# Windowed attention with sinks: which engine scales which four heads, and the order of VectorE's work in a tile step

## The chip, the cores and the metric

One core of a Trainium2 chip. The time is the device time of one execution in microseconds; the kernel before was run three times and the median is taken. The profile is of one further execution, taken by the hardware profiler.

## The reference, cut to what matters

The whole program is a chain of four attention layers and their feed-forward layers on 2 x 1024 tokens of 128 channels. The change touches one of them, attention over a window of 128 keys plus 4 sink keys, 8 heads of 16 channels:

```python
scores = jnp.einsum('bhtd,bhsd->bhts', q, k) * SCALE   # q, k with rotary embedding
qp = jnp.einsum('bhtd,hd->bht', q[..., :3], head_dirs)
kp = jnp.einsum('bhsd,hd->bhs', k[..., :3], head_dirs)
scores = scores + head_scales[None, :, None, None] * (qp[..., :, None] * kp[..., None, :])
allowed = (j <= i) & ((j < SINKS) | (j >= i - WINDOW + 1))
scores = jnp.where(allowed[None, None, :, :], scores, -jnp.inf)
attn = jax.nn.softmax(scores, axis=-1)
out = jnp.einsum('bhts,bhsd->bhtd', attn, v)
out = out.transpose(0, 2, 1, 3).reshape(B, T, C)
return out @ Wo                                        # added to the residual x
```

The program layer-normalises x before this, and adds the result to x.

## The kernel before

The stage is the class `Sinks`. Its work is cut into 16 tiles of 128 queries (8 for each of 2 sequences). A tile u has 8 heads; heads 0 to 3 are its first half (q = 0), heads 4 to 7 its second (q = 1), and each half is two pairs g of heads. A tile's scores are 8 heads of 256 keys (its own block and the one before) and 4 sinks. The buffers `s_prob`, `s_max`, `s_sum` and `s_inv` have two places, used by even and odd tiles.

Each engine has its own hand-written list, in program order, and semaphores are all that ties the lists together. The five lists run through `for u in range(16)`. In step u:

- **TensorE** (`tensor`, loop at L2213): `transposes(u)` turns the four pairs of scaled probabilities (L2168, 16 transposes; pairs 0 and 1 wait for `probs_ready[0]`, pairs 2 and 3 for `probs_ready[1]`) and the sink columns (L2174); `output(u - 1)` (L2203) waits for ScalarE's copy of the turned sinks of tile u (L2284); `sink_scores(u + 2)` (L2153) waits for `out_used`, the residual update of tile u - 1; `scores(u + 2)` (L2140) waits, pair by pair, for `scores_read` of tile u + 1; `values(u, q)` (L2188, L2193) ends the step.
- **ScalarE** (`scalar`): copies of pairs 0 and 1 from PSUM (L2270), exponentials of the first half of tile u + 1 (L2263), copies of pairs 2 and 3, copy of the turned sinks (L2284), exponentials of the second half of tile u + 1 (L2263), copy of the weighted values (L2293).
- **VectorE** (`vector`, loop at L2423): `normalised(u)` is reciprocal (L2384), four scalings (L2390) and the sinks' scaling (L2391) of the first half; `inverse(u)` is the reciprocal of the second half (L2397); `masked(u + 1, q)` adds the mask to two pairs' scores out of PSUM (L2372, "evicts" them), takes the maximum (L2377) and negates it (L2379); `update` adds the output to the residual (L2402); `sinks(u + 2)` adds the mask to the sink scores (L2362).
- **GpSimd** (`gpsimd`): the second half's scaling, sinks (L2066) and the 1024 columns (L2068), after `inverse(u)`; and the layer norm's power (L2058) after tiles 1 and 5.

The query, key and value projections of the next 512 tokens are spread over the steps as "turns" (`slot(u, n)`): the turns q and q_swapped fall in steps 0, 3 and 7, k and k_swapped in steps 1, 4 and 8, x and value in the first of these and the one after. VectorE's part of a turn is `rotate` (L2329, L2331, L2334, L2338), after TensorE's projection (L2114). Steps 1 and 5 end with `stats` (layer norm statistics), steps 2 and 6 hold `normalise` (L2316). The loop of VectorE before:

```python
for u in range(TILES):
    normalised(u)
    slot(u - 1, 2)
    inverse(u)
    if u in self.NORM_AT:
        normalise(self.NORM_AT[u])
    if u + 1 < TILES:
        masked(u + 1, 0)
    slot(u, 0)
```

Of the kernel before, what the change touches and what calls it, by code (L numbers as in the profile page):

```python
# [20 lines left out]
ALU = mybir.AluOpType  # L21
# [7 lines left out]
TILES = TOKENS // P  # L29
# [86 lines left out]
def spread(ap, n):  # L116

    return ap.unsqueeze(2).broadcast_to([ap.shape[0], ap.shape[1], n])
# [64 lines left out]
class Moe:  # L183
# [61 lines left out]
    def gpsimd(self, pool):  # L245
        K, S, nc = self.K, self.S, self.K.nc
        chain = Chain(pool, K.s_pool)
        chain.at(K.pool_steps)
        pool.wait_ge(S.var_ready, 1)
        chain(nc.gpsimd.memset(K.m_half, -0.5))  # L250
        chain.settle()
        for b in range(BATCH):
            at = slice(b * M_TILES, (b + 1) * M_TILES)
            pool.wait_ge(S.var_ready, b + 1)
            chain(nc.gpsimd.tensor_tensor(K.m_rstd[:, at], K.m_var[:, at], K.m_half, ALU.pow))
            chain.settle()
            chain(nc.gpsimd.tensor_tensor(K.m_r1sq[:, at], K.m_rstd[:, at], K.m_rstd[:, at], ALU.mult))
            chain.settle()
            chain(nc.gpsimd.tensor_tensor(K.m_var2[:, at], K.m_r1sq[:, at], K.m_moments[:, at, 1], ALU.mult))
            chain.settle()  # L260
            alone(K, pool)
            chain(nc.gpsimd.tensor_scalar(K.m_r1sq[:, at], K.m_var2[:, at], EPS, 1.0, ALU.add, ALU.mult))
            chain.settle()
            nc.gpsimd.tensor_tensor(K.m_rstd2[:, at], K.m_r1sq[:, at], K.m_half, ALU.pow).then_inc(S.rstd_ready, 1)
            pool.wait_ge(S.rstd_ready, b + 1)
        for b in range(BATCH):
            pool.wait_ge(S.pos_ready, b + 1)
            pool.wait_ge(K.s_cleared, 16 * BATCH)
            for t in range(M_TILES):
                for k in range(2):  # L270
                    nc.gpsimd.indirect_dma_start(K.d_slots[b], bass.IndirectOffsetOnAxis(K.m_pos[:, b, k, t:t + 1], 0),
                                                 K.m_rows[:, b * M_TILES + t, :], None).then_inc(self.scattered[b], 16)
        for b in range(BATCH - self.hand_over):
            self.gather(pool, b)
        K.pool_steps = chain.base + chain.steps
# [1723 lines left out]
S_WIN = 2 * P  # L1999
S_KEYS = S_WIN + S_SINKS  # L2000
QUAD = 4


class Sinks:
# [48 lines left out]
    def gpsimd(self, pool):  # L2053
        K, S, nc = self.K, self.S, self.K.nc

        def rstd(c):
            pool.wait_ge(S.var_ready, c + 1)
            nc.gpsimd.tensor_tensor(K.s_rstd[:, c], K.s_var[:, c], K.half[:, :], ALU.pow).then_inc(S.rstd_ready, 1)  # L2058

        def normalised(u):  # L2060
            pool.wait_ge(S.inverted, u + 1)
            quad, r = slice(QUAD, 2 * QUAD), u % 2
            if u >= 2:
                pool.wait_ge(S.sinks_T_done, u - 1)
            p = K.s_prob[:, r, quad, 0:S_WIN]
            nc.gpsimd.tensor_tensor(K.s_sink_prob[:, r, quad, :], K.s_prob[:, r, quad, S_WIN:], spread(K.s_inv[:, r, quad], S_SINKS), ALU.mult)\  # L2066
                .then_inc(self.probs_ready[1], 1)
            nc.gpsimd.tensor_tensor(p, p, spread(K.s_inv[:, r, quad], S_WIN), ALU.mult).then_inc(self.probs_ready[1], 1)  # L2068

        rstd(0)  # L2070
        rstd(1)
        for u in range(TILES):
            normalised(u)
            if u in self.STATS_AT:
                rstd(self.STATS_AT[u])

    def tensor(self, pe):
        K, S, nc = self.K, self.S, self.K.nc
# [76 lines left out]

        def transposes(u):
            for g in range(S_PAIRS):
                pe.wait_ge(self.probs_ready[g // 2], (u + 1) * (1 + g // 2))
                if g < 2 and u:
                    pe.wait_ge(S.probs_T_copied, S_PAIRS * (u - 1) + g + 3)  # L2160
                elif g < 2:
                    pe.wait_ge(S.fold_copied, 1)
                    pe.wait_ge(S.value_copied, 1)
                else:
                    pe.wait_ge(S.probs_T_copied, S_PAIRS * u + g - 1)
                for n in range(2):
                    for half in range(2):
                        m = nc.tensor.transpose(K.bank[4 + g % 2][:, (2 * n + half) * P:(2 * n + half + 1) * P],  # L2168
                                                K.s_prob[:, u % 2, 2 * g + n, half * P:(half + 1) * P], K.w.ident)
                m.then_inc(S.probs_T_done, 1)  # L2170
            pe.wait_ge(S.sink_read, min(u + 2, TILES))
            if u:
                pe.wait_ge(S.value_sum_copied, u)
            nc.tensor.transpose(K.bank[7][0:S_H * S_SINKS, 3 * P:4 * P], K.s_sink_prob[:, u % 2].rearrange("p h j -> p (h j)"),  # L2174
                                K.w.ident).then_inc(S.sinks_T_done, 1)
# [121 lines left out]
    def vector(self, dve):  # L2297
        K, S, nc = self.K, self.S, self.K.nc
# [57 lines left out]
        def sinks(u):  # L2356
            kind = min(u % S_TILES, 2)
            dve.wait_ge(S.sink_done, u + 1)
            if u >= 2:
                dve.wait_ge(self.probs_ready[0], u - 1)  # L2360
                dve.wait_ge(self.probs_ready[1], 2 * (u - 1))
            tt(K.s_prob[:, u % 2, :, S_WIN:], K.bank[7][:, 0:S_H * S_SINKS].rearrange("p (h j) -> p h j", h=S_H),  # L2362
               K.w.s_sink_mask[:, kind, :].rearrange("p (h j) -> p h j", h=S_H), ALU.add).then_inc(S.sink_read, 1)

        def masked(u, q):
            kind = min(u % S_TILES, 2)
            if q == 0 and u >= 2:
                dve.wait_ge(S.probs_T_done, S_PAIRS * (u - 1))
            for g in range(2 * q, 2 * q + 2):
                dve.wait_ge(S.scores_done, S_PAIRS * u + g + 1)  # L2370
                mask = K.w.s_mask[:, kind, :].unsqueeze(1).broadcast_to([P, 2, S_WIN])
                tt(K.s_prob[:, u % 2, 2 * g:2 * g + 2, 0:S_WIN], K.bank[g].rearrange("p (n k) -> p n k", n=2), mask, ALU.add)\  # L2372
                    .then_inc(S.scores_read, 1)
            dve.wait_ge(S.sink_read, u + 1)
            dve.wait_ge(S.scores_read, S_PAIRS * u + 2 * q + 2)
            quad = slice(QUAD * q, QUAD * (q + 1))
            ch(nc.vector.tensor_reduce(K.s_max[:, u % 2, quad], K.s_prob[:, u % 2, quad, :], AXX, ALU.max))  # L2377
            ch.settle()
            nc.vector.tensor_scalar(K.s_neg[:, u % 2, quad], K.s_max[:, u % 2, quad], -1.0, None, ALU.mult).then_inc(S.max_ready, 1)  # L2379

        def normalised(u):
            quad = slice(0, QUAD)
            dve.wait_ge(S.exp_done, 2 * u + 1)
            ch(nc.vector.reciprocal(K.s_inv[:, u % 2, quad], K.s_sum[:, u % 2, quad]))  # L2384
            ch.settle()
            if u >= 2:
                dve.wait_ge(S.sinks_T_done, u - 1)
            for h in range(QUAD):
                p = K.s_prob[:, u % 2, h, 0:S_WIN]
                nc.vector.tensor_scalar(p, p, K.s_inv[:, u % 2, h:h + 1], None, ALU.mult)  # L2390
            tt(K.s_sink_prob[:, u % 2, quad, :], K.s_prob[:, u % 2, quad, S_WIN:], spread(K.s_inv[:, u % 2, quad], S_SINKS), ALU.mult)\  # L2391
                .then_inc(self.probs_ready[0], 1)

        def inverse(u):
            quad = slice(QUAD, 2 * QUAD)
            dve.wait_ge(S.exp_done, 2 * u + 2)
            nc.vector.reciprocal(K.s_inv[:, u % 2, quad], K.s_sum[:, u % 2, quad]).then_inc(S.inverted, 1)  # L2397

        def update(u):
# [20 lines left out]
        masked(0, 0)  # L2420
        masked(0, 1)
        sinks(1)
        for u in range(TILES):  # L2423
            normalised(u)
            slot(u - 1, 2)
            inverse(u)
            if u in self.NORM_AT:
                normalise(self.NORM_AT[u])
            if u + 1 < TILES:
                masked(u + 1, 0)  # L2430
            slot(u, 0)
            if u == S_TILES - 3:
                sink_operands(1)
            if u:
                update(u - 1)
            if u + 2 < TILES:
                sinks(u + 2)
            if u + 1 < TILES:
                masked(u + 1, 1)
            slot(u, 1)  # L2440
            if u in self.STATS_AT:
                stats(self.STATS_AT[u])
# [880 lines left out]
```

## Time and profile before

| what | value |
|---|---|
| time, median of 3 runs | 2022.16 us (2019.95 to 2023.99) |
| profiled execution, its own time | 2022.84 us |
| its span, first to last instruction | 2021.0 us (1.84 us lie around it) |
| busy: PE, VectorE, ScalarE, GpSimd | 1621.0, 1198.6, 897.6, 369.1 us |
| the stage's loop | from 1086 us to 1346 us of the span |
| mean granted TensorE clock, whole span | 0.852 of full speed |

The stages follow one another through the residual, so what a stage loses or gains reaches the end. In a timeline row the first number is the start, the second the time from the first to the last instruction of the merged group, then engine, line, operation, tiles; a bracket names the idle time of that engine just before and what ended it. PEld are weight loads. T stands below for the start of `transposes(u)` on TensorE, the first row of L2168 of a step.

### The profile page before, as it was taken

What the parts mean: (1) busy time and instruction counts of PE and PEld (TensorE: products, weight loads), DVE (VectorE), ACT (ScalarE), POOL (GpSimd) and SP (SyncE); (2) the same over time, 40 slices, a digit from 0 to 9 for tenths busy, and PEclk for the clock granted to TensorE, in tenths of its full rate; (3) what the DMA queues carried; (4) which work ended last, traced back from release to release, by engine and by line L of the source; (5) the groups of instructions that cost most, each with busy time, mean ns of one, the idle gap of its engine ahead of it and who ended that gap; (6) DMA issues with size and microseconds to landing.
All of it is one profiled execution on the core that took longest, in us unless ns stands there. A gap on an engine that the chain in (4) does not pass through costs nothing. (4 is left out here: it accounts for less than half of the span.)

```text
span 2021.0 us, 28229 instructions
## 1 busy us (share of the span) xinstructions
PE 1621.0 (80%) x9467; PEld 1031.3 (51%) x9467; DVE 1198.6 (59%) x2598; ACT 897.6 (44%) x2027; POOL 369.1 (18%) x399
## 2 busy tenths in 40 slices
PE   3993899999499897599466878866674989999967
PEld 2893588887399564366344555544441222222224
DVE  6343465554634667775975554459457777878713
ACT  1671244442167335132323444543321777878852
POOL 4333000000423500000221110112120122222220
PEclk9996999999589899699676666558776899999988
DMA  9311000000031100000000000000004131110000
GB/s 363 107 53 30 1 1 1 1 1 1 21 103 53 30 1 1 0 1 1 0 0 1 1 1 1 1 1 1 1 16 126 41 79 42 41 41 2 2 1 21
DMA packets 47127, 60.01 MB, mean 30 GB/s; under 512 B 4688, under 2 KB 41616, under 8 KB 44688
## 3 DMA queue, kind: packets, MB, share of 16 engines
q1 hardware_dynamic: 42896, 49.87, 8.4%
q0 software_dynamic: 4096, 8.40, 1.4%
q8 instruction: 78, 1.28, 0.3%
q14 instruction: 57, 0.47, 0.1%
HBM read 34.33 MB, written 17.63 MB: 26 GB/s over the span
## 5 line engine op out<-in xcount | busy, mean ns | idle before, releaser
L3035 DVE TENSOR_REDUCE scratch<-psum 128x1 f32<-128x1024 f32 x256 | 300.6, 1219 | 84.5 <-PE psum L2858 84.5
L2995 ACT ACTIVATE scratch<-psum 128x512 f32<-128x512 f32 x512 | 273.0, 600 | 66.6 <-PE psum L2886 65.6
L2886 PE MATMUL psum<-w_moe,scratch 75*128 75x512 bf16 x512 | 164.3, 393 | 13.2 <-DMA w_moe<-dense_max 9.5
L2899 PE MATMUL psum<-scratch 128*32 128x512 f32 x1024 | 139.0, 615 | 0.7 <-ACT scratch L2995 0.7
L2886 PEld LDWEIGHTS psum<-w_moe,scratch 75*128 75x128 bf16 x512 | 39.8, 97 | 185.6 <-ACT scratch L2995 128.2
L452 ACT ACTIVATE scratch<-psum,w_moe 128x128 f32<-128x128 f32 x368 | 105.1, 368 | 41.6 <-PE psum L377 41.4
L2857 PE MATMUL psum<-scratch,w_moe 64*128 64x512 bf16 x256 | 91.6, 412 | 24.9 <-DVE scratch L3035 13.0
L883 ACT ACTIVATE scratch<-psum 128x512 f32<-128x512 f32 (+1 forms) x88 | 50.6, 595 | 136.5 <-PE psum L789 83.3
L1042 DVE COPY scratch<-psum 128x512 f32<-128x512 f32 x64 | 44.0, 687 | 104.4 <-PE psum L769 104.3
L377 PE MATMUL psum<-scratch 128*128 128x128 f32 x736 | 101.6, 282 | 2.5 <-DVE scratch L599 1.6
L1262 ACT ACTIVATE scratch<-psum 128x512 f32<-128x512 f32 x72 | 43.0, 597 | 133.7 <-PE psum L1196 133.6
L393 PE MATMUL psum<-w_moe,scratch 128*128 x736 | 98.8, 276 | 3.6 <-ACT scratch L452 3.0
L2263 ACT ACTIVATE scratch<-scratch 128x260 f32<-128x260 f32 x128 | 63.7, 500 | 83.9 <-DVE scratch L2379 83.9
L377 PEld LDWEIGHTS psum<-scratch 128*128 128x128 f32 x736 | 92.6, 198 | 4.5 <-DVE scratch L599 4.0
L1214 PEld LDWEIGHTS psum<-w_routed,scratch 128*128 128x128 f32 x576 | 75.4, 191 | 33.3 <-issue 27.3
L393 PEld LDWEIGHTS psum<-w_moe,scratch 128*128 128x128 f32 x736 | 89.5, 191 | 5.4 <-issue 4.9
L2790 POOL TENSOR_TENSOR scratch<-normed,scratch 128x16 f32<-128x16 f32 x16 | 46.5, 2906 | 239.7 <-ACT normed L2987 239.7
L282 POOL DMA_INDIRECT scratch<-moe_out,scratch x64 | 61.5, 961 | 125.0 <-DMA moe_out<-scratch 106.5
L1195 PE MATMUL psum<-scratch,w_routed 128*128 128x512 f32 x144 | 76.1, 610 | 3.0 <-DVE scratch L1357 1.6
L789 PEld LDWEIGHTS psum<-scratch 128*128 128x128 f32 x512 | 67.2, 197 | 20.4 <-issue 10.3
L1214 PE MATMUL psum<-w_routed,scratch 128*128 128x128 f32 x576 | 76.1, 275 | 0.3
L1196 PE MATMUL psum<-scratch,w_routed 128*128 128x512 f32 x144 | 75.3, 605 | 0.0
(371 smaller groups left out, 3392.3 us busy)
## 6 DMA issues: line engine op xcount, KB each, us to landing
moe_out<-scratch SPq DMA_DIRECT2D x8, 512.0 KB, 3.3
dense_parts<-scratch SPq DMA_DIRECT2D x8, 384.0 KB, 3.5
w_moe<-dense_parts SPq DMA_DIRECT2D x16, 192.0 KB
scratch<-dense_parts SPq DMA_DIRECT2D x16, 192.0 KB
moe_slots<-residual SPq DMA_DIRECT2D x2, 1472.0 KB, 15.3
w_window<-in_window SPq DMA_DIRECT2D x1, 2372.5 KB, 14.8
w_routed<-in_routed SPq DMA_DIRECT2D x1, 2248.0 KB, 19.8
w_moe<-in_moe SPq DMA_DIRECT2D x1, 2133.0 KB, 9.2
```

The lines of the kernel that those rows point to most:

```text
L377: i = nc.tensor.matmul(K.bank[3 + n % 2][:, h * P:(h + 1) * P], K.m_expert[:, n % 2, h * P:(h + 1) * P], K.m_slot_T[:, n % 2, :], start=Tr ...
L393: i = nc.tensor.matmul(K.bank[5 + n % 2][:, 0:D], K.m_hidden[:, n % 2, h * P:(h + 1) * P], w2[:, bass.ds(e * (HC * D) + h * D, D)], start= ...
L452: i = nc.scalar.activation(K.m_hidden[:, n % 2, h * P:(h + 1) * P], K.bank[3 + n % 2][:, h * P:(h + 1) * P], ACT.Gelu, bias=K.w.moe_b1[:, ...
L789: i = nc.tensor.matmul(bank[:, n * SUB:(n + 1) * SUB], K.w_g[:, 4 * j + n, :], K.w_xT[:, batch, at:at + SUB], start=True, stop=True)
L1195: nc.tensor.matmul(K.bank[2 + n % 2], wg, K.r_xT[:, c, :], start=True, stop=True)
L1196: nc.tensor.matmul(K.bank[4 + n % 2], wu, K.r_xT[:, c, :], start=True, stop=True).then_inc(S.gate_up_done, 1)
L1214: i = nc.tensor.matmul(out_bank[c % 2][:, t * P:(t + 1) * P], K.r_hidden[:, n % 2, t * P:(t + 1) * P], w, start=(j == 0 and t == 0), stop= ...
L2857: nc.tensor.matmul(bank, K.e_query[0:E_TILE, n, h, q:q + P], K.e_key[0:E_TILE, n, h, 0:CHUNK], start=True, stop=True)
L2886: nc.tensor.matmul(K.bank[4 + e % 3], K.e_key[rows, n, h, kt * P:(kt + 1) * P], K.e_query[rows, n, h, half * CHUNK:(half + 1) * CHUNK], st ...
L2899: m = nc.tensor.matmul(K.bank[7][32 * h:32 * h + 32, :], K.e_quad[:, q % 2, kt, h, :], K.e_prob[:, g % 2, h, :], start=(kt == 0), stop=(kt ...
L2995: nc.scalar.activation(K.e_prob[:, g % 2, h, :], K.bank[4 + (QUAD * g + h) % 3], ACT.Exp, scale=E_D ** -0.5)\
L3035: nc.vector.tensor_reduce(K.e_max[:, w % 2, column:column + 1], K.psum[:, 2 * (at % 2) * CHUNK:2 * (at % 2 + 1) * CHUNK], AXX, ALU.max, ne ...
```

## The change

Heads change hands: GpSimd scales the first four heads of a tile, VectorE the last four, and the semaphore counts follow. VectorE's order in a step becomes: reciprocal of the first half, eviction of the next tile's first half, reciprocal and scaling of the second half, the turn's rotation and the layer norm, eviction of the next tile's second half, and only then the turn of slot 0, the residual update and the sinks. The lists of TensorE and ScalarE keep their order.

```diff
--- before.py
+++ after.py
@@ -2059,13 +2059,13 @@
 
         def normalised(u):
             pool.wait_ge(S.inverted, u + 1)
-            quad, r = slice(QUAD, 2 * QUAD), u % 2
+            quad, r = slice(0, QUAD), u % 2
             if u >= 2:
                 pool.wait_ge(S.sinks_T_done, u - 1)
             p = K.s_prob[:, r, quad, 0:S_WIN]
             nc.gpsimd.tensor_tensor(K.s_sink_prob[:, r, quad, :], K.s_prob[:, r, quad, S_WIN:], spread(K.s_inv[:, r, quad], S_SINKS), ALU.mult)\
-                .then_inc(self.probs_ready[1], 1)
-            nc.gpsimd.tensor_tensor(p, p, spread(K.s_inv[:, r, quad], S_WIN), ALU.mult).then_inc(self.probs_ready[1], 1)
+                .then_inc(self.probs_ready[0], 1)
+            nc.gpsimd.tensor_tensor(p, p, spread(K.s_inv[:, r, quad], S_WIN), ALU.mult).then_inc(self.probs_ready[0], 1)
 
         rstd(0)
         rstd(1)
@@ -2155,7 +2155,7 @@
 
         def transposes(u):
             for g in range(S_PAIRS):
-                pe.wait_ge(self.probs_ready[g // 2], (u + 1) * (1 + g // 2))
+                pe.wait_ge(self.probs_ready[g // 2], (u + 1) * (2 - g // 2))
                 if g < 2 and u:
                     pe.wait_ge(S.probs_T_copied, S_PAIRS * (u - 1) + g + 3)
                 elif g < 2:
@@ -2357,8 +2357,8 @@
             kind = min(u % S_TILES, 2)
             dve.wait_ge(S.sink_done, u + 1)
             if u >= 2:
-                dve.wait_ge(self.probs_ready[0], u - 1)
-                dve.wait_ge(self.probs_ready[1], 2 * (u - 1))
+                dve.wait_ge(self.probs_ready[0], 2 * (u - 1))
+                dve.wait_ge(self.probs_ready[1], u - 1)
             tt(K.s_prob[:, u % 2, :, S_WIN:], K.bank[7][:, 0:S_H * S_SINKS].rearrange("p (h j) -> p h j", h=S_H),
                K.w.s_sink_mask[:, kind, :].rearrange("p (h j) -> p h j", h=S_H), ALU.add).then_inc(S.sink_read, 1)
 
@@ -2379,21 +2379,21 @@
             nc.vector.tensor_scalar(K.s_neg[:, u % 2, quad], K.s_max[:, u % 2, quad], -1.0, None, ALU.mult).then_inc(S.max_ready, 1)
 
         def normalised(u):
-            quad = slice(0, QUAD)
-            dve.wait_ge(S.exp_done, 2 * u + 1)
+            quad = slice(QUAD, 2 * QUAD)
+            dve.wait_ge(S.exp_done, 2 * u + 2)
             ch(nc.vector.reciprocal(K.s_inv[:, u % 2, quad], K.s_sum[:, u % 2, quad]))
             ch.settle()
             if u >= 2:
                 dve.wait_ge(S.sinks_T_done, u - 1)
-            for h in range(QUAD):
+            for h in range(QUAD, 2 * QUAD):
                 p = K.s_prob[:, u % 2, h, 0:S_WIN]
                 nc.vector.tensor_scalar(p, p, K.s_inv[:, u % 2, h:h + 1], None, ALU.mult)
             tt(K.s_sink_prob[:, u % 2, quad, :], K.s_prob[:, u % 2, quad, S_WIN:], spread(K.s_inv[:, u % 2, quad], S_SINKS), ALU.mult)\
-                .then_inc(self.probs_ready[0], 1)
+                .then_inc(self.probs_ready[1], 1)
 
         def inverse(u):
-            quad = slice(QUAD, 2 * QUAD)
-            dve.wait_ge(S.exp_done, 2 * u + 2)
+            quad = slice(0, QUAD)
+            dve.wait_ge(S.exp_done, 2 * u + 1)
             nc.vector.reciprocal(K.s_inv[:, u % 2, quad], K.s_sum[:, u % 2, quad]).then_inc(S.inverted, 1)
 
         def update(u):
@@ -2421,13 +2421,15 @@
         masked(0, 1)
         sinks(1)
         for u in range(TILES):
+            inverse(u)
+            if u + 1 < TILES:
+                masked(u + 1, 0)
             normalised(u)
             slot(u - 1, 2)
-            inverse(u)
             if u in self.NORM_AT:
                 normalise(self.NORM_AT[u])
             if u + 1 < TILES:
-                masked(u + 1, 0)
+                masked(u + 1, 1)
             slot(u, 0)
             if u == S_TILES - 3:
                 sink_operands(1)
@@ -2435,8 +2437,6 @@
                 update(u - 1)
             if u + 2 < TILES:
                 sinks(u + 2)
-            if u + 1 < TILES:
-                masked(u + 1, 1)
             slot(u, 1)
             if u in self.STATS_AT:
                 stats(self.STATS_AT[u])
```

## Rows read from the trace of the kernel before

**Rows 1.** timeline, undisturbed step, tiles 12 and 13 (start us, us, engine, line)

```profile
1293.31 3.82 PE L2168 MATMUL psum<-w_const,scratch 128*128 128x128 f32 x16
...
1299.13 0.68 PE L2203 MATMUL psum<-w_sinks,scratch 128*128 128x128 f32 x4 [1.89 <-ACT scratch L2284]
...
1300.94 2.44 PE L2140 MATMUL psum<-scratch 32*128 32x256 f32 x10
...
1301.15 1.28 DVE L2372 TENSOR_TENSOR scratch<-psum,w_sinks 128x512 f32<-128x512 f32 x2
...
1302.55 0.53 PEld L2140 LDWEIGHTS psum<-scratch 32*128 32x128 f32 x4 [0.25 <-DVE scratch L2372]
...
1304.01 0.51 ACT L2263 ACTIVATE scratch<-scratch 128x260 f32<-128x260 f32 x1 [5.03 <-DVE scratch L2379]
...
1306.13 0.18 DVE L2397 RECIPROCAL scratch<-scratch 128x4 f32<-128x4 f32 x1 [0.82 <-ACT scratch L2263]
1306.23 1.27 DVE L2372 TENSOR_TENSOR scratch<-psum,w_sinks 128x512 f32<-128x512 f32 x2
...
1307.33 0.90 PE L2168 MATMUL psum<-w_const,scratch 128*128 128x128 f32 x3
```

**Rows 2.** timeline of step 1, which has a projection turn

```profile
1105.01 1.45 PE L2168 MATMUL psum<-w_const,scratch 128*128 128x128 f32 x8
...
1105.25 0.69 DVE L2331 TENSOR_TENSOR scratch<-psum,w_sinks 128x512 f32<-128x512 f32 x1 [3.44 <-PE psum L2114]
...
1108.96 1.74 PE L2168 MATMUL psum<-w_const,scratch 128*128 128x128 f32 x8 [2.50 <-POOL scratch L2068]
...
1109.51 0.51 ACT L2263 ACTIVATE scratch<-scratch 128x260 f32<-128x260 f32 x1 [2.37 <-DVE scratch L2379]
...
1110.70 1.92 PE L2114 MATMUL psum<-normed_T,w_sinks 128*128 128x512 f32 x2
...
1112.86 0.68 PE L2203 MATMUL psum<-w_sinks,scratch 128*128 128x128 f32 x4 [0.24 <-ACT scratch L2284]
```

**Rows 3.** timeline of step 2, which has a layer norm

```profile
1123.09 1.01 POOL L2058 TENSOR_TENSOR scratch<-scratch,minus_half 128x4 f32<-128x4 f32 x1 [14.19 <-DVE scratch L2309]
...
1124.36 2.66 DVE L2316 TENSOR_SCALAR normed<-residual,scratch 128x128 f32<-128x128 f32 x4
...
1125.42 1.48 PE L2168 MATMUL psum<-w_const,scratch 128*128 128x128 f32 x8
...
1129.80 0.51 ACT L2263 ACTIVATE scratch<-scratch 128x260 f32<-128x260 f32 x1 [2.21 <-DVE scratch L2379]
...
1133.14 1.19 PE L2203 MATMUL psum<-w_sinks,scratch 128*128 128x128 f32 x4 [3.78 <-ACT scratch L2284]
```

**Rows 4.** GpSimd's scaling pass, durations ns min/median/max

```profile
L2068 POOL TENSOR_TENSOR scratch<-scratch x16: 1892/1893/1972, 1087.9 to 1333.6; 128x1024 f32<-128x1024 f32 x16
```

**Rows 5.** timeline of step 0

```profile
1086.34 1.14 DVE L2390 TENSOR_SCALAR scratch<-scratch 128x256 f32<-128x256 f32 x4
...
1087.62 1.97 PE L2168 MATMUL psum<-w_const,scratch 128*128 128x128 f32 x8 [1.63 <-DVE scratch L2391]
```

**Rows 6.** groups by line in the stage's loop: TensorE's scores

```profile
L2140 PE MATMUL psum<-scratch 32*128 32x256 f32 x224 | 49.7, 620 | 2.3 <-DVE scratch L2372 2.3
...
L2140 PEld LDWEIGHTS psum<-scratch 32*128 32x128 f32 x224 | 31.9, 295 | 10.4 <-DVE scratch L2372 6.6
```

**Rows 7.** timeline of the last step

```profile
1335.51 1.97 PE L2168 MATMUL psum<-w_const,scratch 128*128 128x128 f32 x8 [1.17 <-POOL scratch L2068]
```

**Rows 8.** timeline of step 1, the two halves of its scores

```profile
1114.43 1.13 PE L2140 MATMUL psum<-scratch 32*128 32x256 f32 x8
...
1116.08 2.08 PE L2140 MATMUL psum<-scratch 32*128 32x256 f32 x8 [0.51 <-DVE scratch L2372]
```

**Rows 9.** windows: busy us by engine, then PEclk, DMA

```profile
1302.00:1303.00 1.00, 1.00 (x9) 0.75 (x8) 0.90 (x2) 0.00 (x0) 0.00 (x0) 0.50 0.00 0
```

**Rows 10.** layer norm's scaling on VectorE, durations ns min/median/max

```profile
L2316 DVE TENSOR_SCALAR normed<-residual,scratch x16: 317/336/1919, 1063.7 to 1196.4; 128x128 f32<-128x128 f32 x16
```

## The prediction

> **What bounds the kernel now.** I read the page's table of slices first, to find the stage, then the waits of each engine within it, then the timeline step by step. The timeline of an undisturbed step shows one closed loop [rows 1]. TensorE starts the transposes at T = 1293.31. ScalarE copies the first two pairs, runs the next tile's first exponentials, copies the other two pairs and the turned sinks; only then may TensorE start the output, at 1299.13, T + 5.82. The residual update and the sink scores follow, and the scores start at 1300.94, 1.81 later. Scores and values fill TensorE until the next transposes at 1307.33, 6.39 later. Together 14.02 us for a step. The reader should see what is not in this loop: the first exponentials start as soon as ScalarE has made its copies, and the scaling of either half is done before TensorE asks for it (GpSimd starts behind the reciprocal at 1306.13 and is ready by about 1308.5, while the second half's transposes come at about 1309.2). VectorE enters only with the eviction of the second half, queued behind the update at 1301.15, which holds the second half of the scores for 0.25 us (the weight load at 1302.55).
>
> Two kinds of step are longer between T and the output. In step 1 VectorE stands at a rotation until TensorE has made its projection (3.44 us); the reciprocal behind it comes late, GpSimd's half comes late (TensorE idle 2.50 us in mid-transposes), and so does the eviction, so that the exponentials wait 2.37 us; the output starts at 1112.86, T + 7.85 [rows 2]. Steps 4 and 8 repeat it. In step 2 the layer norm stands ahead of the eviction, the exponentials wait 2.21 us, and the output starts at 1133.14, T + 7.72 [rows 3]. Step 6 repeats that.
>
> **The change, part by part.** *Undisturbed steps.* The eviction of both halves moves ahead of update and sinks. The chain T to output to scores keeps its length, since ScalarE's and TensorE's lists are unchanged; the exponentials of the second half, at 1304.01 now, will start right behind the sink copy, which nobody was waiting for. What goes is the wait of the scores' second half. Over the loop the weight loads sat 6.6 us behind the eviction and the matmuls 2.3 us [rows 6]; these are the two ends, and I take the middle, 4.5 us, as in most steps the wait is a short one of the loads alone, which matmuls in flight partly cover.
>
> *Steps 1, 4 and 8.* The first half is now scaled by GpSimd from a reciprocal that stands ahead of the rotation, and the second half by VectorE, also ahead of it. So neither the 2.50 us wait nor the 2.37 us wait remains. Late next is TensorE itself: 3.82 us from the first transpose to the end of the last [rows 1], 0.3 for the sinks' transpose and gaps (estimate, a single transpose beside those 16), 1.92 for the projection [rows 2], then the output at about T + 6.05. Each gives 1.8 us, together 5.4.
>
> *Steps 2 and 6.* The eviction no longer waits for the layer norm, and the output should come at T + 5.82 as in rows 1: 7.72 - 5.82 = 1.9 us. The output then falls where an undisturbed step has it, at 0.68 us for its four matmuls in place of 1.19 [rows 1, 3], so 0.5 more: 2.4 for step 6. In step 2 one thing is new: GpSimd does the layer norm's power ahead of the scaling, from 1123.09 to 1124.10 [rows 3], and the scaling (0.2 and 1.89 [rows 4]) then ends at about 1126.2, so the transposes start about 1.0 later than at 1125.42. Step 2 gives 1.4. In step 6 the statistics are done earlier, so I charge nothing there.
>
> *Step 0.* Today VectorE's four scalings take 1.14 us and release TensorE at 1087.62 [rows 5]. GpSimd needs about 2.1 from the reciprocal, and the second half waits behind an eviction of about 2.9 and the 1.6 of VectorE's own scaling (both worked out below). This loses about 1.0.
>
> *Last step.* The second half of tile 15 is late by 1.17 us [rows 7], because its eviction stood behind the update of tile 13. That goes: 1.2.
>
> *What costs nothing, and its cover.* Swapping the halves leaves each engine's instruction count alone. VectorE's new wait is for the second exponentials, and behind it stand the second eviction, the update and the sinks. In an undisturbed step VectorE is free about 8 us after T. The scores that it evicts next start at T + 7.63 [rows 1] and their first half takes up to 2.1 [rows 8]; with 2.86 for the eviction (1301.15 to 1304.01 [rows 1]) and 1.6 for the scaling (1.14 for four scalings [rows 5] and two operations of about 0.2) the second half is ready at about T + 14.2. It is asked for half a transpose group, 1.9 us, into the next step, at T + 13.8 + 1.9 = 15.7. So 1.5 us of cover. The second eviction ends about 3.3 us into the new step, while the update waits for the output's end at about 6.5: 3 us of cover. Without it each microsecond of lateness is paid in each step. SP has no part; GpSimd's list only changes halves.
>
> Sum: -4.5 - 5.4 - 2.4 - 1.4 + 1.0 - 1.2 = -13.9 us. From the profiled execution's own 2022.84 us this gives 2008.9, say 2009. That execution lies 0.7 us above the median of 2022.16, which the range takes in.
>
> The layer norm's scaling shows what two engines at once can cost: one of its instructions took 1919 ns against a median of 336 [rows 10], and its group of four took 2.66 us just as GpSimd's pass ran [rows 3]. In the new order an eviction of 2.86 us lies between the reciprocal that starts GpSimd (about 2.3 us with its start) and VectorE's scalings, so I add nothing. The Trainium skill, page "SBUF — State Buffer", section "Who interferes with whom", says that VectorE's tensor_scalar in its two-port mode and a GpSimd instruction lock each other out for a whole instruction, whichever came first; the slowest row above agrees with it. By that rule alone, with the pass held into the scalings, VectorE's scaling would end 1.6 us later in each step, which is about the cover, and the gain would be 2 to 3 us smaller, some 2011.5.
>
> **The rivals.** *TensorE loses its fast stretch.* The output and the first half of the scores often run fast right after the idle time that the change shortens: 0.68 us against 1.19 for the output [rows 2, 3], 1.13 against 2.08 for eight scores [rows 8]. If the fast stretch goes with the idle time, up to 0.5 + 0.95 us is lost in a step, and ten such steps eat 14.5: about 2023, no change. For it: the clock is at its lower level, 0.50 of full speed, in the midst of a step's scores [rows 9], so nothing in the rows promises the fast one to fuller work. Against: the fast output of rows 1 follows the transposes after 5.8 us, and the change brings the output of the held steps to that distance.
>
> *TensorE gains one.* In the microsecond at 1302 TensorE is busy all the time and granted 0.50 [rows 9], and the output after the idle time is fast [rows 1]. So the rows speak against a faster clock from fuller work. Still, were the scores' second half fast too, about 0.95 us in each of ten steps [rows 8] would give 1999. The Trainium skill, page "TensorE: Matmul & The Clock Gate", section "HAM oscillation — how this bites in real kernels", has it that filling idle gaps keeps the clock up; by that rule this rival is the outcome.
>
> *The held outputs stay held.* If steps 1, 2, 4, 6 and 8 find another wait of the same length, only 4.5 + 1.2 - 1.0 remain: 2018. Against: each of those waits has its own bracket in rows 2 and 3, and all of them lie in VectorE's order.
>
> *Slower: GpSimd's pass holds VectorE.* If the pass held the eviction too (1.9 us) and the scaling after it (1.6, from 1919 less 336 ns [rows 4, 10]), the second half would be 3.5 us late, 2.0 past the cover of 1.5; in 15 steps 30 us, that is 2039. It decides from 1.5 us of lateness on. For it: the 1919 ns. Against: a pair of mask additions takes 1.28 us where no pass runs (1301.15) and 1.27 beside the pass (1306.23) [rows 1].
>
> **How the numbers follow.** A measurement of this kernel can tell about 0.2%, 4 us, from no change. Chances: forecast 0.70, lost fast stretch 0.13, gained one 0.05, held outputs 0.05, slower 0.07. Faster by over 0.2%: 0.70 + 0.05 + 0.05 = 0.80 (2018 lies at the edge of its side); same 0.13; slower 0.07. The range: the forecast's own bounds are the waits of 2.3 to 6.6 us, a microsecond for step 0's estimate and 2 us of clock in the held outputs, 2003 to 2015. Reaching to the held outputs above and part of the way to the fast stretch below gives 2001 to 2018.
>
> **What would show it.** Right: in steps 1, 4 and 8 no wait for GpSimd within the transposes and the output near T + 6; in steps 2 and 6 the exponentials without a wait; the scores' wait for evictions gone in all steps; undisturbed steps of about 13.8 us; step 0 and the start of step 2 about 1 us later. Wrong: transposes of the second half waiting for VectorE's scaling; scores slower throughout the stage; an undisturbed step changed by more than 0.5 us either way, which would mean that the loop isn't the one named above.

## The result and the profile after

The changed kernel takes 1961.3 us, the median of 3 runs (1960.57 to 1963.13), against 2022.16 before: ratio 0.9701, interval 0.9679 to 0.9723. That is 61 us faster where 13 were forecast, and outside the range. All of it lies in this stage: its last residual update starts at 1284.4 us of the span where it started at 1345.4, and ahead of the stage the two traces agree to half a microsecond.

I read the steps of both timelines from the same five marks on TensorE: start of the transposes, output, first score, first value (the first row of L2193), next transposes. Summed over steps 0 to 13 (us):

| stretch | before | after |
|---|---|---|
| transposes to first score | 116.7 | 101.3 |
| first score to first value | 67.4 | 35.0 |
| first value to next transposes | 49.6 | 40.8 |
| steps 0 to 13 | 233.7 | 177.1 |
| steps 14 and 15 | 24.0 | 19.3 |

Over half of the gain stands in the second row, of which the prediction had asked only 4.5 us. The timeline of step 12 after the change shows it (start us, us, engine, line; the answer to [rows 1]):

```profile
1239.27 3.38 PE L2168 MATMUL psum<-w_const,scratch 128*128 128x128 f32 x16
...
1240.36 1.28 DVE L2372 TENSOR_TENSOR scratch<-psum,w_sinks 128x512 f32<-128x512 f32 x2
...
1244.70 0.25 ACT L2284 ACTIVATE scratch<-psum 32x128 f32<-32x128 f32 x1
...
1245.09 0.96 PE L2203 MATMUL psum<-w_sinks,scratch 128*128 128x128 f32 x4 [2.33 <-ACT scratch L2284]
...
1246.64 0.61 PE L2153 MATMUL psum<-scratch 128*128 128x32 f32 x2 [0.59 <-DVE residual L2402]
...
1247.17 2.10 PE L2140 MATMUL psum<-scratch 32*128 32x256 f32 x16
...
1249.60 1.08 PE L2193 MATMUL psum<-scratch 128*32 128x128 f32 x16
...
1252.35 0.90 PE L2168 MATMUL psum<-w_const,scratch 128*128 128x128 f32 x3
```

The second half is evicted at 1240.36, 1.09 us into the step, ahead of the update; in [rows 1] that eviction starts at 1301.15, 7.84 into its step. The output comes 5.82 us after the transposes, as before, and the scores 2.08 later. What differs is the scores themselves: all sixteen matmuls stand in one group of 2.10 us, and the first value comes 2.43 us after the first score; before, it came 3.64 after it (steps 10 to 13). Eight alone had taken 2.08 at the slow clock too [rows 8]. The second eight therefore run almost wholly beside the first.

A step with the fast clock, step 2 after the change (the answer to [rows 3]):

```profile
1115.11 3.38 PE L2168 MATMUL psum<-w_const,scratch 128*128 128x128 f32 x16 [3.00 <-POOL scratch L2068]
...
1120.46 0.68 PE L2203 MATMUL psum<-w_sinks,scratch 128*128 128x128 f32 x4 [0.64 <-ACT scratch L2284]
...
1122.03 1.18 PE L2140 MATMUL psum<-scratch 32*128 32x256 f32 x16
...
1124.87 1.09 PE L2168 MATMUL psum<-w_const,scratch 128*128 128x128 f32 x8
```

Sixteen scores take 1.18 us here, the whole step 9.76 against 16.42. The 3.00 us ahead of its transposes are the new wait that was forecast, behind GpSimd's pass, since the layer norm's power went first; they lie in step 1, which took 15.56 us. The waits of TensorE in the stage's loop (us in total, times, longest):

```profile
PE psum L2203 <- ACT scratch L2284: 19.1, 14, 2.3
...
PE psum L2168 <- POOL scratch L2068: 8.9, 5, 3.0
PE psum L2168 <- DVE scratch L2391: 7.5, 8, 1.5
```

No wait for an eviction is left (2.3 us in [rows 6]). Waits of the transposes for the two scalings come to 16.4 us, where the same view of the kernel before has 10.9 (8.8 behind GpSimd, 2.1 behind VectorE). So they grew, and the kernel got faster all the same. In step 1, where [rows 2] had 2.50 us of wait behind GpSimd and 2.37 in front of the exponentials, there is 0.82 behind VectorE and none in front of them, and the output follows at T + 4.99:

```profile
1099.55 1.09 PE L2168 MATMUL psum<-w_const,scratch 128*128 128x128 f32 x8
...
1101.21 0.51 ACT L2263 ACTIVATE scratch<-scratch 128x260 f32<-128x260 f32 x1
...
1101.46 1.09 PE L2168 MATMUL psum<-w_const,scratch 128*128 128x128 f32 x8 [0.82 <-DVE scratch L2391]
...
1104.54 0.68 PE L2203 MATMUL psum<-w_sinks,scratch 128*128 128x128 f32 x4 [1.01 <-ACT scratch L2284]
```

The scores' own row in the groups by line, the answer to [rows 6] (line, engine, operation, shapes, count | busy us, mean ns | idle):

```profile
L2140 PE MATMUL psum<-scratch 32*128 32x256 f32 x224 | 23.1, 527 | 0.0
```

224 matmuls took 49.7 us in [rows 6] and take 23.1 here.

The granted clock of the stage's loop, one window of each kernel (busy us of PE, PEld, DVE, ACT, POOL, then PEclk, DMA). Before:

```profile
1087.00:1346.00 259.00, 208.60 (x1232) 139.02 (x1232) 128.67 (x308) 112.48 (x351) 35.28 (x34) 0.63 0.00 1
```

After:

```profile
1088.00:1284.00 196.00, 148.61 (x1230) 104.51 (x1231) 124.42 (x305) 110.14 (x351) 32.97 (x33) 0.81 0.00 1
```

The mean clock rose from 0.63 to 0.81 of full speed (its levels are 0.50 and 1.00, that is 1.2 and 2.4 GHz). TensorE's busy time fell from 208.6 to 148.6 us with the same instructions, and the rest of the window, in which it stood idle, only from 50.4 to 47.4. That is the main thing to read here: the gain is 60 us of TensorE's busy time and 3 us of its waiting. What the clock does by itself shows in the stretch from the first value to the next transposes, where no wait stood in either of these steps: it took 2.75 us at the slow level (steps 10 to 13 before) and 1.56 at the fast one (step 2 after). Each profile is one execution, and the clock of a given step differs between executions of the same kernel: in steps 10 to 14 it was 0.67 in this profile of the changed kernel and 0.73 in a second one.

### The profile page after: what moved, and what is told of

It is laid out like the page before. It is cut to its first block and busy times, and to the rows that moved or that the text cites. A ratio compares the mean times of both kernels' runs of the same rounds, so it can differ in the third digit from the quotient of the medians.

```text
span 1961.3 us, 28229 instructions
## 1 busy us (share of the span) xinstructions
PE 1563.0 (80%) x9467; PEld 999.3 (51%) x9467; DVE 1194.7 (61%) x2598; ACT 895.2 (46%) x2027; POOL 369.0 (19%) x399
## 5 line engine op out<-in xcount | busy, mean ns | idle before, releaser
L2886 PE MATMUL psum<-w_moe,scratch 75*128 75x512 bf16 x512 | 164.2, 393 | 12.6 <-DMA w_moe<-dense_max 8.9
L377 PE MATMUL psum<-scratch 128*128 128x128 f32 x736 | 101.3, 282 | 2.5 <-DVE scratch L599 1.6
L271 POOL DMA_INDIRECT moe_slots<-scratch x64 | 62.2, 972 | 42.2 <-issue 30.2
## 6 DMA issues: line engine op xcount, KB each, us to landing
w_window<-in_window SPq DMA_DIRECT2D x1, 2372.5 KB, 13.8
```

The costliest lines, as they stand in the source:

```text
L377: i = nc.tensor.matmul(K.bank[3 + n % 2][:, h * P:(h + 1) * P], K.m_expert[:, n % 2, h * P:(h + 1) * P], K.m_slot_T[:, n % 2, :], start=Tr ...
L2886: nc.tensor.matmul(K.bank[4 + e % 3], K.e_key[rows, n, h, kt * P:(kt + 1) * P], K.e_query[rows, n, h, half * CHUNK:(half + 1) * CHUNK], st ...
```

## The experiments

Three theories. **A**, joined scores: matmuls of the two halves run side by side, and holding the second half costs that, not only its bracket. **B**: the swap of the halves between GpSimd and VectorE makes the gain. **C**: the clock is a second part of the gain, and follows what TensorE did before.

### Order alone

The kernel before, with one line moved on VectorE:

```diff
             if u + 1 < TILES:
                 masked(u + 1, 0)
+                masked(u + 1, 1)
             slot(u, 0)
...
                 sinks(u + 2)
-            if u + 1 < TILES:
-                masked(u + 1, 1)
             slot(u, 1)
```

> The kernel before with one edit: the eviction of the next tile's second half moves ahead of the slot-0 turn, the update and the sinks; engines keep their heads. Theory A (joined scores): a held second half costs more than its 0.25 us wait, because eight scores and then eight more take 3.65 us from first score to first value, while sixteen released together take 1.3 (fast clock) to 2.4 us (slow). It then needs the order alone: first score to first value falls from 67 us over steps 0 to 13 to 35 to 48, undisturbed steps fall from 14.0 to about 13.1, and the waits for GpSimd within the transposes of steps 1, 4 and 8 stay at 2 to 2.5 us: 1985 to 2000 us. Theory B (the swap of the engines' halves does it): the order alone gives only the brackets of the trace, some 5 us: about 2017 us.

Measured: 1980.4 us, ratio 0.9791 (0.9762 to 0.9819), 43 us faster and a little below A's range of times. First score to first value fell from 67.4 to 40.1 us. Step 12 of its timeline, and its wait for GpSimd:

```profile
1267.19 2.10 PE L2140 MATMUL psum<-scratch 32*128 32x256 f32 x16
...
1269.62 1.08 PE L2193 MATMUL psum<-scratch 128*32 128x128 f32 x16
```

```profile
PE psum L2168 <- POOL scratch L2068: 12.5, 7, 2.9
```

The scores are joined as in the changed kernel, and the waits for GpSimd are all there, 12.5 us. That B makes the whole gain is out: seven tenths of it need no swap.

### Swap alone

The changed kernel, with the second eviction put back behind update and sinks:

```diff
-            if u + 1 < TILES:
-                masked(u + 1, 1)
             slot(u, 0)
...
                 sinks(u + 2)
+            if u + 1 < TILES:
+                masked(u + 1, 1)
             slot(u, 1)
```

> The changed kernel with one edit undone: the eviction of the second half goes back behind update and sinks; the engines' halves stay swapped. Theory A: the scores' second half is held again, undisturbed steps return to 14.0 us and first score to first value to about 3.65 us in each; what stays is the earlier output in steps 1, 2, 4, 6 and 8 (7.7 to 8.1 us down to 5 to 6 after the start of the transposes) and a little clock: 2000 to 2010 us. Theory B: nearly all of the gain stays: 1965 to 1975 us.

Measured: 2012.5 us, ratio 0.9936 (0.9919 to 0.9952), 12 to 13 us faster than before and a little slower than A's range. First score to first value stayed at 66.0 us and undisturbed steps at about 14.0. The two parts alone, 43 and 12 to 13, come to some 5 us less than the 61 of both together. Step 12:

```profile
1287.04 1.36 PEld L2140 LDWEIGHTS psum<-scratch 32*128 32x128 f32 x8
...
1288.65 0.53 PEld L2140 LDWEIGHTS psum<-scratch 32*128 32x128 f32 x4 [0.25 <-DVE scratch L2372]
...
1290.68 1.08 PE L2193 MATMUL psum<-scratch 128*32 128x128 f32 x16
```

The loads of the second half wait the 0.25 us of [rows 1] again, and the first value comes 3.64 us after the first score. What a reader should see is how small the bracket is beside what it costs. Eight loads take 1.36 us, so the wait begins only when 1.36 of the first half's 2.08 us are gone; the time in which the second half could have run beside it is in no wait row.

### A fence between the halves

The changed kernel, with a wait of TensorE on its own scores:

```diff
                         pe.wait_ge(S.scores_read, S_PAIRS * (u - 1) + g + 1)
+                if q:
+                    pe.wait_ge(S.scores_done, S_PAIRS * u + 2)
```

> The changed kernel with one wait added on TensorE: the second eight matmuls of a tile's scores start only once the first eight have ended, as the semaphore of the scores themselves tells. No other engine is touched. Theory A: the two halves can't run side by side, first score to first value rises by 0.8 to 1.6 us in each of 14 steps, and the clock may fall as well: 1978 to 1995 us. The view of the prediction (a held half costs its bracket of 0.25 us, at most 0.9): 1964 to 1970 us.

Measured: 2009.0 us, ratio 0.9921 (0.9905 to 0.9938). Against the changed kernel's 0.9701 that is some 45 us more, and more than A had asked. Step 12 (the edit shifts the lines by 2):

```profile
1289.06 2.08 PE L2142 MATMUL psum<-scratch 32*128 32x256 f32 x8
...
1291.32 0.80 PE L2142 MATMUL psum<-scratch 32*128 32x256 f32 x2 [0.19 <-PE psum L2142]
...
1293.32 1.08 PE L2195 MATMUL psum<-scratch 128*32 128x128 f32 x16
```

First score to first value is 4.26 us. No engine but TensorE was touched, so the loss is TensorE's own.

### The same wait behind both halves

The control: the fence behind all sixteen.

```diff
                 scores(u + 2)
+                pe.wait_ge(S.scores_done, S_PAIRS * (u + 3))
```

> The control to the fence between the halves: the same kind of wait on TensorE's own scores, but behind all sixteen of a tile, so that the halves still run side by side and only the drain is paid. Theory A: what cost 48 us there was the lost side-by-side running, so here 0.2 to 0.8 us a step: 1963 to 1975 us. If a wait on TensorE's own work as such costs so much (drain, and the clock after it): 1995 to 2010 us.

Measured: 1981.9 us, ratio 0.9786 (0.9762 to 0.9810), between the two expectations: a wait on TensorE's own work costs 17 to 18 us by itself, with what the clock adds. Step 11 shows sixteen scores in 2.10 us and the drain behind them, the time in which TensorE finishes them before it may start anything else:

```profile
1253.16 2.10 PE L2140 MATMUL psum<-scratch 32*128 32x256 f32 x16
...
1255.45 0.79 PE L2188 MATMUL psum<-scratch 32*128 32x128 f32 x2 [0.19 <-PE psum L2140]
```

At the slow clock the first value now comes 3.01 us after the first score where the changed kernel has 2.43, three times what the row shows as idle. So of the fence's 45 us some 17 would come from any such wait, and about 28 are the lost running side by side, each with what the clock adds to it. The split is rough, as the runs of this kernel lay between 1976.8 and 1989.7.

### The order within the sixteen

The changed kernel, with the four pairs issued in turn for each n.

```diff
-            for q in range(2):
-                for g in (2 * q, 2 * q + 1):
...
-                for n in range(2):
-                    for g in (2 * q, 2 * q + 1):
+            for g in range(S_PAIRS):
...
+            for n in range(2):
+                for g in range(S_PAIRS):
```

> The changed kernel with the scores issued in another order: for each n all four pairs one after the other, so that neighbouring matmuls always sit in four different row groups; all four waits for the evictions come first. Theory A, read strictly (matmuls in different row groups run side by side, two in one row group follow one another): the sixteen take 0.3 to 0.7 us less in each of 14 steps, if the first half's later end doesn't hold VectorE: 1952 to 1959 us. If the order within the sixteen doesn't matter: 1961 us; if VectorE's first eviction, which now waits for a later end of its scores, holds the transposes of the second half: up to 1970 us.

Measured: 1966.6 us, ratio 0.9712 (0.9689 to 0.9735), not to be told from the changed kernel. First score to first value is 36.0 us against 35.0, and 2.43 in a step at the slow clock, as in the changed kernel. The strict reading of A misses: released together, the order within the sixteen made no difference.

### Unread work for the clock

Eight transposes of the identity into a free bank (the filler), behind the sinks' transpose, in steps 10 to 14:

```diff
+            if 10 <= u < TILES - 1:
+                pe.wait_ge(S.value_copied, CHUNKS)
+                for n in range(8):
+                    nc.tensor.transpose(K.bank[6][:, 0:P], K.w.ident, K.w.ident)
```

In the changed kernel:

> The changed kernel with eight transposes of the identity, whose results nobody reads, put on TensorE behind the sinks' transpose in steps 10 to 14, where it now sits idle for about 2 us until ScalarE's copy. Theory C (the clock is the second half of the gain, and follows what TensorE did before): the fast level holds on into output, scores and values, undisturbed steps fall from about 13.1 to 10.5 to 11.5 us: 1953 to 1958 us. If the clock doesn't follow such work, or the filler delays the output: 1961 to 1965 us.

Measured: 1948.5 us, ratio 0.9619 (0.9602 to 0.9635), against 0.9698 (0.9685 to 0.9712) for the changed kernel in the later runs below; the time, too, is below the expected 1953 to 1958. Steps 10 to 13 took 9.40 us each instead of 11.4 to 13.3 (11.8 to 12.0 in the second profile of the changed kernel), below the expected 10.5 to 11.5. Steps 10 to 14 as one window, first in the changed kernel, then with the filler, and step 12 (the edit shifts some lines by 4):

```profile
1214.50:1275.20 60.70, 46.61 (x362) 34.65 (x358) 36.49 (x88) 33.17 (x110) 10.33 (x10) 0.67 0.00 1
```

```profile
1216.60:1262.50 45.90, 33.84 (x402) 27.20 (x398) 34.93 (x84) 33.15 (x111) 10.34 (x10) 1.00 0.01 2
```

```profile
1239.04 1.04 PE L2179 MATMUL psum<-w_const 128*128 128x128 f32 x8
...
1240.38 0.68 PE L2207 MATMUL psum<-w_sinks,scratch 128*128 128x128 f32 x4 [0.30 <-ACT scratch L2288]
...
1241.95 1.18 PE L2140 MATMUL psum<-scratch 32*128 32x256 f32 x16
...
1243.23 0.64 PE L2197 MATMUL psum<-scratch 128*32 128x128 f32 x16
```

The clock is at its upper level throughout, 1.00, where it was 0.67. The filler takes 1.04 us of a stretch in which TensorE had waited for ScalarE, and the output comes sooner, not later.

In the kernel before:

> The kernel before with the same filler in steps 10 to 14. Theory C: some of the scores, values and transposes of these five steps get the fast level; with the second half of the scores still held by its eviction the steps fall from 14.0 to 12 to 13 us: 2014 to 2020 us. If the clock is no part of it: 2022 to 2026 us.

Measured: 2025.1 us, ratio 0.9995 (0.9985 to 1.0004). Steps 10 to 13 took 13.80 us each, where they had taken 13.85 to 14.53. The window of steps 10 to 14, without the filler and with it:

```profile
1265.00:1332.30 67.30, 54.26 (x357) 39.03 (x357) 34.33 (x82) 32.92 (x107) 9.32 (x9) 0.60 0.00 1
```

```profile
1266.00:1332.00 66.00, 57.68 (x397) 42.57 (x397) 34.31 (x82) 32.96 (x107) 9.28 (x9) 0.65 0.00 1
```

The clock rose only from 0.60 to 0.65. C's expectation misses here: filling one idle stretch bought nothing that the runs can tell while the scores' second half was held.

Filler and fence between the halves together:

> The changed kernel with the filler of steps 10 to 14 and with the fence between the halves of the scores in all steps. Theory A with C (the clock holds only where the scores run side by side): steps 10 to 14 at 13 to 15 us, like the fence alone, whatever the filler does: 2002 to 2010 us. If the filler holds the clock by itself: steps 10 to 14 at 10 to 11 us, and 15 to 20 us less than the fence alone: 1988 to 1995 us.

Measured: 2001.3 us, ratio 0.9876 (0.9861 to 0.9891), 8 to 9 us less than the fence alone, between the two expectations and nearer to the first. Steps 10 to 13 took 12.6 to 13.5 us, where the fence alone has 14.5 to 15.2. Steps 10 to 14, with the fence alone and with both:

```profile
1251.80:1321.30 69.50, 55.02 (x361) 38.16 (x357) 33.34 (x79) 33.16 (x110) 10.33 (x10) 0.62 0.00 1
```

```profile
1252.90:1314.70 61.80, 50.84 (x402) 37.19 (x398) 32.39 (x76) 33.21 (x111) 10.35 (x10) 0.76 0.01 1
```

The clock is 0.76 against 0.62: the filler lifted it somewhat here, and held it fully only in the changed kernel, where the scores are joined.

### The reciprocal earlier, and a faster version

The changed kernel with `inverse(u + 1)` ahead of the sinks, and the layer norm's power behind GpSimd's scaling:

```diff
+        inverse(0)
         for u in range(TILES):
-            inverse(u)
             if u + 1 < TILES:
                 masked(u + 1, 0)
...
                 update(u - 1)
+            if u + 1 < TILES:
+                inverse(u + 1)
             if u + 2 < TILES:
                 sinks(u + 2)
...
             normalised(u)
-            if u in self.STATS_AT:
-                rstd(self.STATS_AT[u])
+            if u - 1 in self.STATS_AT:
+                rstd(self.STATS_AT[u - 1])
```

> The changed kernel with the reciprocal of the next tile's first half moved ahead of the sinks, the slot-1 turn and the statistics on VectorE (and GpSimd's layer norm power behind the scaling of the following tile). In the profile of the changed kernel the transposes wait 8.9 us for GpSimd in five steps; this takes those waits away. Theory A and C leave nothing else in their place: 1952 to 1958 us. If VectorE's own second half is late by the same time (it waits 7.5 us in eight steps): 1958 to 1963 us.

Measured: 1966.6 us, ratio 0.9711 (0.9697 to 0.9725), no gain, and slower than either expectation. The waits of the transposes:

```profile
PE psum L2168 <- DVE scratch L2391: 12.0, 8, 3.1
...
PE psum L2168 <- POOL scratch L2068: 2.5, 1, 2.5
```

GpSimd's went from 8.9 to 2.5 us and VectorE's rose from 7.5 to 12.0. Step 1 fell from 15.56 to 12.48 us. Step 2 rose by 2.1, as VectorE's half came 3.1 us late there, and steps 8 and 10 rose by 2 each at the slow clock.

The changed kernel was run again, beside the filler with the fence above and two more versions of the filler.

> The changed kernel itself, unedited, on the chip of this call, as the measure for the other three: 1961 us, ratio to the kernel before 0.970.

Measured: 1964.7 us, ratio 0.9698 (0.9685 to 0.9712).

The filler moved directly ahead of the output, in steps 6 and 10 to 15:

```diff
+            if u == 6 or u >= 10:
+                pe.wait_ge(S.value_copied, 3 if u == 6 else 4)
+                pe.wait_ge(S.sink_value_ready, 2)
+                for n in range(8):
+                    nc.tensor.transpose(K.bank[6][:, 0:P], K.w.ident, K.w.ident)
             if u:
                 output(u - 1)
```

> The changed kernel with the unread transposes in steps 6 and 10 to 15, now straight ahead of the output (the other steps have a turn's result in the bank that the filler would write). Theory C: steps 10 to 14 at 9.4 us as with the filler of five steps, step 6 from 12.5 to about 10, step 7 perhaps shorter, step 15 by up to 1: 1942 to 1948 us. If the earlier filler's gain was a chance of the clock's phase: 1955 to 1963 us.

Measured: 1947.3 us, ratio 0.9619 (0.9606 to 0.9633). Step 6 took 9.40 us, a little under what was foreseen, but no more was gained than with the first filler that the runs can tell.

The same with the early reciprocal:

> The same filler together with the early reciprocal. The early reciprocal alone gave steps 1 and 5 some 2 to 3 us and lost as much in step 8 and 10 at the slow clock. Theory C: with the clock held in the filler's steps the loss in step 10 goes, and a little of the gain shows: 1938 to 1948 us. If the early reciprocal only moves the waits: the same as the filler alone.

Measured: 1942.9 us, ratio 0.9596 (0.9583 to 0.9610), the fastest version of the study, 1% ahead of the changed kernel.

## Why the prediction failed

**The failing step is the scores' term** ("What goes is the wait of the scores' second half"), sized at 4.5 us between 2.3 and 6.6. It named the right wait and had its price wrong: the order alone, which is this term with the last step's 1.2 us, gave 43 us. The prediction took the idle time in front of the second half's loads [rows 6] for the cost of holding it. But a held half costs the time in which it would have run beside the other half, and that is idle in no row. The trace of the kernel before already told it: eight scores in 2.08 us at the slow clock and 1.13 at the fast one [rows 8], and, ahead of the loop, the first tile's sixteen with nothing to hold them:

```profile
1077.54 1.16 PE L2140 MATMUL psum<-scratch 32*128 32x256 f32 x16
```

Sixteen in 1.16 us, eight in 1.13. The Trainium skill, page "TensorEngine Tiling (Array Packing)", section "Key Properties", says that different tiles of the array can load weights and multiply in parallel. The trace agrees: pairs 0 to 3 sit in four 32-row groups, and sixteen matmuls took 2.10 us where eight took 2.08.

At the slow clock the joined scores are worth 3.64 - 2.43 = 1.2 us a step, about 17 us over 14 steps. The rest of the 43, some 26 us, most likely goes with the clock, which no run shows by itself. For it: in the order-alone kernel the granted clock of the loop was 0.72 against 0.63, and the stretch from first value to next transposes fell from 49.6 to 38.9 us without any edit that touches it. How the 43 us divide more exactly is not settled, since no run held the clock still.

**The clock** stood among the rivals with 0.05 for a gain and 0.13 for a loss; a gain is what happened, and larger than that rival's 1999 had it. The argument against it was that a TensorE busy all the time ran at 0.50 [rows 9]. That row shows that being busy did not raise the clock while half of the scores was held; it did not tell what the clock would do once they ran together. The filler brought the clock of steps 10 to 14 from 0.67 to 1.00 in the changed kernel, and only from 0.60 to 0.65 in the kernel before, although TensorE never sat idle for more than 0.8 us there. The rule of the Trainium skill, page "TensorE: Matmul & The Clock Gate", section "HAM oscillation — how this bites in real kernels", that filling idle gaps keeps the clock up, is borne out by the first of these measurements; the second stands against it.

**Steps 1, 2, 4, 6 and 8, step 0 and the last step.** These terms come to -9.4 us, or -8.2 without the last step's, which hangs on the order. The swap alone measured 12 to 13 us, and its stretch from transposes to output fell by 12.2 us (85.7 to 73.5 over steps 1 to 13). So they were too small by 4 to 5 us, the clock's part included. Steps 1, 4 and 8, forecast at T + 6.05, have their output at T + 4.99 to 5.00, and steps 2 and 6, forecast at 5.82, at 5.35 and 4.99: the waits in front of the first exponentials are gone as forecast, and the outputs lie below the floor that the prediction took, as those transposes ran at the fast clock in whole or in part (eight take 1.09 us in step 1 above, 1.97 in [rows 5]). The delay of step 2 by GpSimd's layer norm power was there (3.00 us of wait, forecast 1.0 of delay). Step 6, where nothing was charged, waits 1.97 us for GpSimd at its start. Step 0 lost about what was charged: its transposes start 0.46 us later on a stage that began 0.4 earlier.

**The cover.** "1.5 us of cover" for VectorE's second half held for steps of 13.8 us. Steps became shorter than that, and the transposes of the second half wait for VectorE's scaling in eight steps (7.5 us). The prediction had named that as a sign of being wrong, and an undisturbed step changed by over 0.5 us as another; it came too, from 14.02 us to 12.8 to 13.3 in steps 11 to 13. Taking away most of the waits for GpSimd only lengthened those for VectorE.

**The slower rival**, GpSimd's pass holding VectorE, came in one step of sixteen. The groups of VectorE's mask additions and scalings after the change (count: ns min/median/max, first and last start):

```profile
L2372 DVE TENSOR_TENSOR scratch<-psum,w_sinks x64: 658/682/692, 1078.8 to 1266.8; 128x512 f32<-128x512 f32 x64
```

```profile
L2390 DVE TENSOR_SCALAR scratch<-scratch x64: 341/349/1312, 1088.7 to 1274.8; 128x256 f32<-128x256 f32 x64
```

No mask addition took over 692 ns, beside a pass or not, so the eviction was not held. The scaling's slowest, 1312 ns against a median of 349, is in the last step, which has no eviction between the reciprocal and the scalings:

```profile
1272.33 1.89 POOL L2068 TENSOR_TENSOR scratch<-scratch 128x1024 f32<-128x1024 f32 x1
...
1273.06 2.10 DVE L2390 TENSOR_SCALAR scratch<-scratch 128x256 f32<-128x256 f32 x4
```

Its four scalings took 2.10 us where every other step's took 1.14 or 1.15. The Trainium skill's rule that the prediction weighed, on page "SBUF — State Buffer", section "Who interferes with whom", agrees with that one row; in the other steps an eviction stands between the two, as the prediction said. It cost TensorE nothing: the transposes of the last step run through without a wait, where [rows 7] had 1.17 us.

```profile
1275.19 3.84 PE L2168 MATMUL psum<-w_const,scratch 128*128 128x128 f32 x16
```

## What to carry to other kernels

Where matmuls sit in different row groups, compare the time of the whole set released at once with that of its parts before pricing a wait between them: the wait row shows only what is left over after the loss. A buffer that is freed late for half of such a set is worth more than its bracket. And where TensorE's granted clock changes between its two levels within a stage, price a change at both: here the mean went from 0.63 to 0.81 with the change.

## What the runs showed of the hardware

Eight unread transposes a step, 1.04 us of extra work, shortened steps from 11.4 to 13.3 us to 9.40, with the granted clock at 1.00; the same work in the kernel before left its steps at 13.8, at 0.65. A wait of TensorE on its own scores cost 17 to 18 us over 14 steps even where both halves had been issued, clock included, much more than the 0.19 us of idle in its row.
